# Query projection by pairs of heads in layer 0, a score bias added by TensorE in layer 3, and routing tables made tile by tile

### What is the reference?

```
# layer 0 attention: 8 heads of 64, softmax over all 746 keys
q, k, v = x @ w_q, x @ w_k, x @ w_v
attn    = softmax(q/8 . k) @ v          # per head
h       = h + attn @ w_out + b_out

# layer 3 attention: one head of 128, causal, linear bias
scores  = (x @ W_qk) @ x.T / sqrt(128) + (j - i) * 0.5     # -inf where j > i
h       = h + softmax(scores) @ (x @ W_v.T + b_v)

# mixtures: each token goes to 1 or 2 of 8, 8, 16, 10 experts; the kernel sorts tokens by expert into
# blocks of 128 slots, gathers rows, runs the experts, and gathers the results back per token
```

### What was edited?

In layer 0 the queries of both heads of a pair are projected in one 128-column product, two fills for 768 positions in place of four; the copy with the two halves of the partitions swapped, which the second head needs, is made by two DMA transfers (for the first pair by TensorE). The projection of the next pair's queries moves from steps 8 and 9 to step 0, the values' from step 0 to 1, the keys' from step 10 to 11, the burst from steps 2 to 7 to steps 3 to 8. The reciprocals are spread over 64 columns by a ScalarE copy and transposed by six TensorE transposes in place of 12 products with a broadcast operand. The output projection goes tile by tile. In layer 3 the bias (two bf16 parts that add up to it) enters the scores by two products with the identity, so VectorE takes the maximum straight from PSUM and ScalarE the exponential too; the two VectorE evacuations of probabilities and values move to ScalarE; the bias is made by GpSimd ahead of layer 2's norms. The gathering of the layer 2 results is split in halves of a sequence. In the routing tables each tile has two instructions whose comparands are one number per partition, in place of three on six tiles with broadcast operands; `slot_f`, `blk_f` and `tok_id` are f32 instead of f16.

```diff
-BURST = 2
+BURST = 3
+SCALED = BURST + 6
-PROJECT = NT - 1
+PROJECT = NT - 2
 # TensorE, project0
+                pair = slice(hp * P, (hp + 1) * P)
+                if kind == "q":
+                    ins = mm(ring.t[:, 0:HALF], W["wq"][:, pair], xs(b, i * HALF, HALF))
                 for j in range(2):
-                    if kind == "q":
-                        ins = mm(ring.t[DH0 * j:DH0 * j + DH0, 0:HALF], W["wq"][:, head], xs(b, i % 2 * HALF, HALF))
...
-            def scale_turn(n):
-                from_dve()
-                for half in range(2):
-                    opened(turn[half])
+            def scale_turn(n, rings):
+                pe.wait_ge(scales_ready, n + 1)
+                for half, ring in enumerate(rings):
+                    opened(ring)
+                    o = ring.t[:, 0, :] if ring in wide else ring.t[:, :]
                     for j in range(3):
-                        for x in range(2):
-                            r = 2 * (3 * half + j) + x
-                            ins = mm(turn[half].t[DH0 * x:DH0 * x + DH0, j * P:(j + 1) * P],
-                                     rsum0[:, r:r + 1].to_broadcast([P, DH0]), ident[:, :])
+                        t = 3 * half + j
+                        ins = pe.transpose(o[:, j * P:(j + 1) * P], rs0[:, t * P:(t + 1) * P], ident[:, :])
...
             for g in range(N0):
                 n, r = divmod(g, HALVES)
                 scores(g)
-                if r == 0:
+                if r == 0 and n + 1 < NPAIR:
+                    for i in range(2):
+                        project0(n + 1, "q", i, turn[i])
+                if r == 1:
                     for i in range(2):
                         project0(n, "v", i, accs[i])
-                if r == 1 and n:
-                    scale_turn(n - 1)
+                    if n:
+                        scale_turn(n - 1, turn)
                 if BURST <= r < BURST + 6 and n:
                     values(n - 1, r - BURST)
-                if 8 <= r < 10 and n + 1 < NPAIR:
-                    for i in range(2):
-                        project0(n + 1, "q", 2 * (r - 8) + i, turn[i])
-                if r == 10 and n + 1 < NPAIR:
+                if r == 11 and n + 1 < NPAIR:
                     for i in range(2):
                         project0(n + 1, "k", i, turn[i])
 # DMA queue of SyncE
+                        sp.dma_start(qT[DH0 * j:DH0 * j + DH0, (n + 1) % 2, 1, :],
+                                     qT[DH0 * (1 - j):DH0 * (2 - j), (n + 1) % 2, 0, :]).then_inc(q_in, 16)
 # ScalarE, layer 0 (called ahead of the exponential of step 1)
+            def scales(n):
...
+                act.activation(rs0.rearrange("p (r d) -> p r d", d=DH0), rsum0.unsqueeze(2).to_broadcast([P, HALVES, DH0]),
+                               ACT.Copy).then_inc(scales_ready, 1)
 # TensorE, scores3
+                for i in range(parts):
+                    mm(ring.t[:, i, 0:w], ident16[:, :], bias3[:, off + i * w:off + (i + 1) * w], True, False)
+                    mm(ring.t[:, i, 0:w], ident16[:, :],
+                       bias3[:, TP:TP + 32].unsqueeze(1).to_broadcast([P, w // 32, 32]), False, False)
+                    ins = mm(ring.t[:, i, 0:w], uT3[:, b % 2, t * P:(t + 1) * P], xs(b, i * w, w), False, True)
 # VectorE, layer 3
-                            ins = dve.scalar_tensor_tensor(
-                                out=s3[:, t % 2, lo:hi], in0=wide[t % 2].t[:, half, 0:hi - lo], scalar=P ** -0.5,
-                                in1=rel[:, off + lo:off + hi], op0=ALU.mult, op1=ALU.add)
-                    dve.tensor_reduce(nm[:, t % 2, 0:1], s3[:, t % 2, 0:n], AX.X, ALU.max, negate=True)\
+                    dve.tensor_reduce(nm[:, t % 2, 0:1], wide[t % 2].t[:, 0:parts, 0:w], AX.XY, ALU.max, negate=True)\
 # GpSimd, layer 3: batch b + 1's second half before the shift, batch b + 2's first half behind it
+                        if layer == 3 and what[0] == "A" and b + 1 < B:
+                            gather_results(m, b + 1, (1,))
...
+                        if layer == 3 and what[0] == "A" and b + 2 < B:
+                            gather_results(m, b + 2, (0,))
 # VectorE, invert
-                    dve.tensor_tensor(slot_hot[:, i % 2, 0:n, :], lane16[:, :].unsqueeze(1).to_broadcast([P, n, P]),
-                                      over(slot_f[:, c0:c0 + n], [P, n, P]), ALU.is_equal)
-                    o = blk_hot[:, i % 2, 0:n, 0:m.blocks]
-                    then(dve.tensor_tensor(o, lane16[:, 0:m.blocks].unsqueeze(1).to_broadcast([P, n, m.blocks]),
-                                           over(blk_f[:, c0:c0 + n], [P, n, m.blocks]), ALU.is_equal))
-                    to_pe(dve.tensor_tensor(o, o, over(tok_id[:, tiles[0]:tiles[0] + n], [P, n, m.blocks]), ALU.mult))
+                    for j in range(n):
+                        dve.tensor_scalar(slot_hot[:, i % 2, j, :], lane16[:, :], slot_f[:, c0 + j:c0 + j + 1], None, ALU.is_equal)
+                        ins = dve.tensor_scalar(blk_hot[:, i % 2, j, 0:m.blocks], lane16[:, 0:m.blocks],
+                                                blk_f[:, c0 + j:c0 + j + 1], tok_id[:, tiles[j]:tiles[j] + 1],
+                                                ALU.is_equal, ALU.mult)
+                    to_pe(ins)
```

More of the change, by code:

```diff
@@ L279, in build @@
         uT3, v3 = part(2 * TP, 2, TP), part(2 * TP, 2, NT, P)
-        s3, p3 = part(2 * TP, 2, TP), part(3 * TP, 3, TP)
+        p3 = part(3 * TP, 3, TP)
         pT3 = part(2 * TP, 2, NT, P)
-        rel = part(TP)
+        bias3 = wmask2.rearrange("p m a c -> p (m a c)")
         used[0] = 0
@@ L302, in build @@
         pos = part(2 * NTT)
-        slot_f, blk_f = sb("slot_f", [P, 2 * NTT], F16), sb("blk_f", [P, 2 * NTT], F16)
+        slot_f, blk_f = part(2 * NTT), part(2 * NTT)
         bias = part(NF * MAXB, NF, MAXB)
@@ L335, in build @@
         b2_in = {k: sem("b2_in_" + k) for k in ("L0", "L2")}
+        sums_ready = sem("sums_ready")
+        scales_ready = sem("scales_ready")
+        q_in = sem("q_in")
         turned0 = sem("turned0")
@@ L340, in build @@
         ys_out = [sem(f"ys_out{i}") for i in range(XG)]
-        yg_in = {(m.name, b, k): sem(f"yg_in_{m.name}_{b}_{k}") for m in MIXES for b in range(B) for k in range(m.k)}
+        yg_in = {(m.name, b, i): sem(f"yg_in_{m.name}_{b}_{i}") for m in MIXES for b in range(B) for i in range(2)}
         combined = sem("combined")
@@ L428, in out_jobs, with widths3 @@
             n, r = divmod(g, HALVES)
-            b = n // PAIRS - 1
-            return [(b, i) for i in range(3) if n % PAIRS == 0 and b >= 0 and r == 9 + i]
+            if n % PAIRS == 0:
+                b, tiles = n // PAIRS - 1, {10: (0, 1), 11: (2,)}
+            else:
+                b, tiles = n // PAIRS - 1, {0: (3,), 2: (4, 5)} if n % PAIRS == 1 else {}
+            return [(b, t) for t in tiles.get(r, ()) if b >= 0]
+        def widths3(t):
+            return (1, (t + 1) * P) if t < 3 else (2, (t + 1) * P // 2)
         def burst_rings():
@@ L484, in turned, with logits_in @@
                     moved(stage, "norm", b, half)
-            def logits_in(stage, q):
+            def logits_in(stage, q, rings=turn):
                 m = MIXES[int(stage[1])]
@@ L490, in logits_in @@
                 for half in range(2):
-                    opened(turn[half])
-                    ins = mm(turn[half].t[0:m.experts, 0:HALF], W["Ws0" if m.name == "L0" else "rw2"][:, :],
+                    opened(rings[half])
+                    ins = mm(rings[half].t[0:m.experts, 0:HALF], W["Ws0" if m.name == "L0" else "rw2"][:, :],
                              xs(q, half * HALF, HALF))
-                    filled(turn[half], ins, (stage, "lgT", q, half))
+                    filled(rings[half], ins, (stage, "lgT", q, half))
             def logits_turn(stage, q):
@@ L981, in _, with project3 @@
             pe.wait_ge(loaded["attn3"], n_loads["attn3"])
-            def project3(b):
-                turned("A3", b)
-                opened(wide[0])
+            def project3(b, what):
+                if what == 0:
+                    turned("A3", b)
                 for half in range(2):
[L986 to L992, removed]
+                    opened(turn[half])
+                    if what == 0:
+                        ins = mm(turn[half].t[:, 0:HALF], W["wqk3"][:, :], xs(b, half * HALF, HALF))
+                    else:
+                        for j in range(3):
+                            ins = mm(turn[half].t[:, j * P:(j + 1) * P], xs(b, (3 * half + j) * P, P), W["wv3"][:, :])
+                    filled(turn[half], ins, ("A3" + "uv"[what], b, half))
             def scores3(b, t):
                 if t == 0:
-                    moved("A3u", b)
-                ring, n = wide[t % 2], (t + 1) * P
+                    for half in range(2):
+                        moved("A3u", b, half)
+                ring, off = wide[t % 2], (NT - 1 - t) * P
+                parts, w = widths3(t)
```

(159 more changed lines are left out.)

126 lines of the change are left out of this document (57 added, 69 removed).

### What did one profiled run look like?

One profiled execution on the slowest core, in us unless ns is written; L12 is line 12 of the kernel. 1 busy time (PEld: TensorE's weight loads), 2 busy tenths in 40 slices (PEclk: granted clock), 3 DMA queues, 4 the chain that ended last, 5 costly groups with the idle time before them and its releaser, 6 DMA issues. The chain is left out here.

```text
span 1820.7 us, 41332 instructions
## 1 busy us (share of the span) xinstructions
PE 1432.3 (79%) x15444; PEld 1032.3 (57%) x15456; DVE 1123.2 (62%) x2964; ACT 770.5 (42%) x1985; POOL 458.8 (25%) x453
## 2 busy tenths in 40 slices
PE   4889898898885777995857883799256787899896
PEld 2445555555544765764845661799145534688854
DVE  2787787777783535576427876554366323578757
ACT  1555454554550444562214551465123231378711
POOL 4000000000000444200540100454662013434274
PEclk8899999999996787997878996799677898999998
DMA  5131222212124120032215001123114000012211
GB/s 84 36 71 37 61 55 60 57 39 69 46 62 124 49 52 18 11 143 68 57 37 174 10 19 44 47 71 64 36 34 135 18 1 1 11 45 60 52 52 52
DMA packets 97078, 98.43 MB, mean 54 GB/s; under 512 B 17910, under 2 KB 76583, under 8 KB 96373
## 3 DMA queue, kind: packets, MB, share of 16 engines
q1 hardware_dynamic: 86965, 75.46, 15.7%
q0 software_dynamic: 9920, 20.34, 4.9%
HBM read 52.26 MB, written 18.31 MB: 39 GB/s over the span
## 5 line engine op out<-in xcount | busy, mean ns | idle before, releaser
L469 PE MATMUL wide<-shared 128*128 128x128 f32 (+2 forms) x3104 | 436.3, 362 | 35.0 <-ACT shared L1402 20.5
L469 PEld LDWEIGHTS wide<-shared 128*128 128x128 f32 (+2 forms) x3104 | 273.5, 181 | 132.5 <-issue 70.7
L469 PE MATMUL accs<-shared 128*128 (+6 forms) x2762 | 275.1, 266 | 60.7 <-DVE shared L2071 47.2
L469 PEld LDWEIGHTS accs<-shared 128*128 128x128 f32 (+2 forms) x2762 | 251.2, 172 | 73.7 <-issue 45.7
L1402 ACT ACTIVATE shared<-wide,attn_w 128x746 f32<-128x746 f32 x192 | 169.7, 884 | 229.0 <-DVE attn_w L1921 228.7
L1282 POOL TENSOR_TENSOR rstd<-ve,nhalf 128x6 f32<-128x6 f32 x35 | 47.0, 1343 | 816.5 <-DVE ve L1799 804.5
L1921 DVE TENSOR_REDUCE attn_w<-wide 128x1 f32<-128x746 f32 x192 | 177.8, 926 | 118.1 <-PE wide L469 117.7
L1258 POOL DMA_INDIRECT shared<-xs,idx x172 | 176.3, 1025 | 284.2 <-PE turn L724 149.8
L1402 ACT ACTIVATE shared<-wide,shared 128x128 f32<-128x128 f32 x564 | 158.5, 377 | 102.5 <-PE wide L469 68.9
L1899 DVE STREAM_TRANSPOSE shared<-shared 128x768 f32<-128x768 f32 x192 | 185.5, 966 | 0.0
L1274 POOL DMA_INDIRECT shared<-ys,pos_i x138 | 143.0, 1036 | 101.4 <-DMA ys<-shared 46.5
(11 more groups left out here) (314 smaller groups left out, 2187.2 us busy)
## 6 DMA issues: line engine op xcount, KB each, us to landing
attn_w<-w_sh SPq DMA_DIRECT2D x128, 96.0 KB, 2.1
attn_w<-attn_w SPq DMA_DIRECT2D x128, 96.0 KB, 2.1
ys<-shared SPq DMA_DIRECT2D x172, 64.0 KB, 1.5
shared<-in_L2w SPq DMA_DIRECT2D x32, 256.0 KB, 5.2
xs<-xn SPq DMA_DIRECT2D x14, 384.0 KB, 3.0
shared<-in_L3w SPq DMA_DIRECT2D x20, 256.0 KB, 5.4
shared<-in_L0w SPq DMA_DIRECT2D x16, 256.0 KB, 5.6
shared<-in_L1w SPq DMA_DIRECT2D x16, 256.0 KB, 4.6
```

What stands on the lines that cost most here:

```text
L469: return pe.matmul(o, l, r, start=start, stop=stop)
```

### How fast was the old version?

| | before |
|---|---|
| median of 3 executions | 1821.15 us (1820.88 to 1821.2) |
| the profiled execution: own time, span | 1822.44 us, 1820.7 us |
| PE, DVE, ACT, POOL busy, share of the span | 79%, 62%, 42%, 25% |
| mean granted TensorE clock | 0.896 of full speed |
| stretch 240 to 300 us (layer 0 attention): PE, DVE, ACT busy; clock | 53.65, 48.21, 32.12 us; 1.00 |
| stretch 1320 to 1380 us (layer 3 attention): PE, DVE, ACT, POOL busy; clock | 31.57, 35.92, 15.74, 33.31 us; 0.72 |

### Did it help?

New time over old: 0.9877, so faster.

The median went from 1821.18 to 1798.99 us, a ratio of 0.9877 with a 95% interval of 0.9864 to 0.989: 22 us faster, where 59 us were forecast, and just outside the range.

The account below looks back on a forecast made before the run. The prediction took TensorE's program order to set layer 0's pace, with VectorE not yet capping. Savings of 36 us in layer 0, 20 in layer 3 and 3 in routing sum to 59 us, giving 1762 us, between 1725 and 1798.

Parts of the forecast that it names:

- 36 from layer 0: Layer 0's attention: 2.8 us a pair, 45 us in all, cut to 36 us because VectorE takes some back.
- 20 from layer 3: Layer 3's attention: bias step off the chain, evacuations off VectorE, shorter rstd waits; 20 us after ScalarE and latencies take part.
- 3 from the tables: Routing tables: twelve short VectorE instructions replace 2.0 us a chunk; 3 us saved for all chunks.
- less work for TensorE and one wait less in its program: Layer 0's pairs: halved query projection, 1.5 us, plus the vanished wait for scaled values, 1.3 us, save 2.8 us a pair.
- 24 had been counted: Layer 0's query projections: one product for both heads roughly halves their TensorE time, 1.5 us a pair.
- The forecast had been 27.0: Layer 0, one pair of heads: 29.8 us long before, to be shortened by 2.8 us.
- the bias step leaving VectorE: Layer 3's scores: the bias leaves each tile's chain, 0.56 us per 384 columns, some 0.8 us a tile, 20 us in all.
- the halved gathers: Layer 3: halved GpSimd gathers shorten the 15.8 us of waits for rstd; no saving of their own given.
- twelve short instructions: Routing tables on VectorE: a chunk should need 1.5 to 2.2 us, against 2.0 us before.
- The way to the other side: Layer 0: ScalarE's copy and waits cost 3 to 4 us a pair, routing instructions cost more; 1835 us; slower: chance 0.04.

### Why was the prediction wrong?

The forecast was 59 us: 36 from layer 0, 20 from layer 3, 3 from the tables. The kernel became 22 us faster, and by the stages' ends in the two profiles layer 3's attention gave 22.8 us, layer 0's 4.2 (1 to 4 with two more kernels that have the same layer 0), and the rest took 1.4. With layer 0 put back to its old form, the kernel still took 1805.9 us against 1822.3.

**The step that failed: less work for TensorE and one wait less in its program shorten each pair by their sum.** The premises held in the main. Query and key projections went from 69.3 to 53.3 us of TensorE's busy time, 16 us less where 24 had been counted, and the 20.8 us of waiting for scaled values ahead of the query projection are gone. But the same change moved the keys' projection from step 10 to step 11, the last of a pair, and left steps 9 and 10 without projections. ScalarE evacuates those keys behind the exponential of step 11, which waits for VectorE's last maximum of the pair, and the next pair's first scores wait for the keys. So TensorE can't run ahead over the border between pairs: ahead of pair 2's first scores it stood 2.71 us, and 22.8 us in all ahead of score products, where the kernel before had 0.3. The prediction asked where the old wait ended; it didn't ask what the first scores of the next pair would wait for in the new order.

**Shown by one moved call.** With ScalarE evacuating the keys ahead of that exponential, and nothing else changed, the kernel took 1782.3 us, 17 us under the changed kernel; layer 0's stage fell from 525.1 to 503.8 us. A plain pair took 29.8 us before, 28.4 after the change and 26.5 with the call moved. The forecast had been 27.0: the saving was there, and the order of ScalarE's program took more than half of it away in this pair, and nearly all in another as plain (29.0, 28.9 and 26.5). TensorE's waits ahead of score products fell from 22.8 to 11.7 us.

**A second new wait, seen in the trace and not taken away by any run.** In six pairs the change put transposes of normalized rows into step 10, in the two rings that the keys use in step 11, and ScalarE empties these rings behind the exponential of step 10. TensorE stood 12.7 us at these six places, 2.1 us each, where the kernel before had 1.5 us of such waits, and 3.7 us for logits at two more. Both waits are the same with the call moved, and the pairs behind the six still begin with a wait of VectorE of 1.45 to 4.23 us there, while pairs 2 and 4, which follow plain pairs, begin with none. Part of what layer 0 still lacks may lie here.

**The clock made the stall dearer.** The prediction's times were taken at full clock, as in the kernel before, where the mean granted clock from 60 to 540 us was 0.99. After the change it was 0.95: from 102 to 105 us it was 0.57, right behind the 2.71 us in which TensorE stood, and four score products took 1.61 us in place of 0.90. The two levels are 1.2 and 2.4 GHz. In slices of 3 us from 75 to 516 us the clock falls below 0.9 at ten places after the change, at four with the call moved, and at one before. The Trainium skill (TensorE: Matmul & The Clock Gate, "HAM oscillation — how this bites in real kernels") describes a kernel that keeps falling to the lower clock because TensorE waits between its bursts of products. This trace agrees, at ten places and with waits for ScalarE where that kernel waits for a DMA transfer. With the call moved, pair 2's start is at 1.00.

**The output projection's new places were a second, smaller loss.** The change spread the output projection from one pair over two, the one that a sequence's end falls into and the one behind it. The second kind grew from 32.3, 32.3 and 33.8 us to 37.9, 37.8 and 36.7, while the first shrank from 33.8 to about 30. With two tiles a step the kernel took 1788.7 us; together with the moved keys 1781.5, no better than the keys alone. Why these two don't add is open. With both, layer 0's stage is 27 us shorter than before (529.3 to 502.0), 9 short of the 36 forecast.

**Layer 3: the size held, its make-up less so.** 20 us were forecast, most of it from the bias step leaving VectorE; 22.8 came. With whole gathers in the old order the kernel lost 9 us, and layer 3's stage 10. So 13 of the 23 are the shorter chain of scores and the moved evacuations together (ScalarE's wait for the maximum fell from 66.8 to 18.2 us), and 10 the halved gathers, which had been named without a number of their own. The bias step alone had been put at 20 us; its rows add up to 16.4 (10.8, 3.3 and 2.3 us for its three widths). That the total came near is in part luck.

**Tables: each chunk became dearer.** 1.5 to 2.2 us were forecast for twelve short instructions, from no row, against 2.0 us for the three long ones, a sum of durations that overlap. From start to start a chunk with 62 blocks took 1.90 us and takes 2.22; with 31 blocks, in layer 0's mixture, it took 1.52 and takes 2.16. The short instruction that tests the block takes 289 ns with 31 columns and 296 with 62. The Trainium skill (VectorE: DVE Perf Modes, "The TRN2 errata — SBUF-src ops pay a fixed extra latency per instruction") states a fixed extra cost for each VectorE instruction whose source is in SBUF; these two durations, 7 ns apart for twice the columns, agree. With the old tables the whole kernel took 1797.6 us, inside the noise of 1799.0, but the stage of layer 1's mixture shows the loss: 71.7 us with the new tables, 69.3 with the old.

**The way to the other side was not the one that bit.** The prediction feared ScalarE's new copy ahead of step 1's exponential, at 3 to 4 us a pair. VectorE's mean wait in steps 1 to 3 fell from 2.7 to 2.4 us a pair, though step 2 alone rose from 0.65 to 1.39; the loss was at step 0, where it rose from 0.78 to 2.75 (the start of the first pair, 9 us, is in both means).

### What carries over to other kernels?

When work is taken out of an engine's program, follow the first instruction of the next round: which evacuation does it need, and behind what does that stand in the other engine's order? A saving inside the round shortens the whole only as far as nothing at the border ties one round's last step to the next one's first. Where a small producer sits in an engine's queue behind a large one that waits for a third engine, try the small one first; here that one move was worth 17 us, where the whole change had brought 22.

### What did the runs show of the hardware?

A stall of less than 3 us was followed by a lower clock, so that it cost more than its own length. In the changed kernel, TensorE stood for 2.71 us between 99.97 and 102.68 and then worked at a granted clock of 0.57 over the next 3 us, while the same place with a stand of 1.01 us, in the kernel with the moved call, kept the clock at 1.00. Short VectorE instructions with one number per partition hardly got shorter with fewer columns: 289 and 296 ns for 31 and 62 f16 columns with two operations, and 244 ns for 128 columns with one.
